# Local attention with stationary values in 64 columns and transposed outputs; first stage with two accumulations ahead of the first gated products

## The chip, the cores and the metric

One core of a Trainium2 chip runs the whole program. TensorE (PE) does the matrix products, VectorE (DVE), ScalarE (ACT) and GpSimd (POOL) the rest, each from an instruction queue of its own, in the order in which the program was written; semaphores are all that ties the queues together. The metric is the device time of one execution in microseconds.

## What is computed

Four layers over `x` of 16 parts of 256 tokens with 256 features, all in float32. Each has a cross attention to a short context and a feed-forward block. Two blocks matter here. The first, of layer 0, adds to a gated product a memory of 1024 experts that is looked up by product keys:

```
q = (hidden_states @ Wq).reshape(b, t, 2, H, RET // 2)
sim = jnp.einsum('btphn,hkpn->pbthk', q, keys)
sc, ix = jax.lax.top_k(sim, KPH)
...
scores, pk = jax.lax.top_k(all_sc, KPH)
w = jnp.einsum('btd,bthkd->bthk', hidden_states, de)
w = jax.nn.silu(w) * jax.nn.softmax(scores, axis=-1)
experts_states = jnp.einsum('bthk,bthkd->btd', w, ue)
mlp = jax.nn.silu(hidden_states @ Wg + bg) * (hidden_states @ Wu + bu) @ Wd + bd
```

The second, of layer 1, is a local transformer of two layers (called a and b in the kernel): 8 heads of 64, windows of 128 tokens, each token looking at its own window and the one before:

```
sim = jnp.einsum('bhwid,bhwjd->bhwij', bq, bk)
sim = jnp.where(mask, -jnp.finfo(sim.dtype).max, sim)
attn = jax.nn.softmax(sim, axis=-1)
out = jnp.einsum('bhwij,bhwjd->bhwid', attn, bv)
...
x = x + o @ wo
```

## The kernel before

The stages run one after the other: L0, L1x, L1f, L2x, L2f, L3. `x` stays in SBUF. The arena is the one large SBUF tensor in which weights and intermediates lie, so nearly all names in the profile read "arena"; lines tell them apart. A product of float32 is two MATMUL instructions in the profile, a transpose is one.

**Stage L0 (`memory`)** goes over the 16 parts. Round i does the feed-forward of part i and the cross attention of part i+2, the latter in rounds 0 to 13. `by_turns` takes one phase (up to a `yield`) of the attention and then one of the feed-forward, on each engine alike, so the order of the queues is fixed by where the `yield`s stand. In a round PE does: queries of the attention (L562), gate and up products of chunks 0 to 7 in pairs (L1900), between them the attention's scores by token (L509, one for each half j of the tokens) and the transposed maxima (L577), then scores by key (L520, L523), the products with the experts' first matrix (L1908), the transposed input of the next part (L379), its queries (L1875), the attention's mixing (L539, L544), the gated product (L1918), transposes and products of the experts' weights (L1927, L1934) and of the next keys (L1884), the attention's output projection (L598), and again L1918, L1927, L1934 for the second half.

DVE: `hidden(m)` is the gated product of a chunk (L2083), `accumulate(j, hh)` picks the experts of head hh for half j and adds them to G (L2116, then L2121 or L2125), `normalise` their sums (L2108, L2110), `combine` multiplies C by G (L2138), `select` finds the top 8 (L2090 to L2103), L735 the maxima of the attention's scores (one for each PSUM bank), L766 and L769 its division, L776 the residual, L351 to L363 the layer norm of the next part (`ln_stats`, `ln_apply`), `add_dve` the residual of the part before (L2143, L2145). ACT: `silu` of a chunk (L2000), `exps` the exponentials of a head (L1985) and of the top 8 (L1980), L658 the attention's exponentials, and copies out of PSUM (L2005, L1970, L1975, L2009). POOL: `sums` adds the two halves of the key scores (L2057), one for each head and half, into a buffer S that `accumulate` of the other half has to have left, and L370 the power for a layer norm.

**Stage L1f (`local`)** has two streams of 8 parts each, x = 0 in banks 0 to 3 and x = 1 in banks 4 to 7. A layer of a stream is a head of 14 phases and a tail of 7. On each engine one phase of stream 0 is followed by one of stream 1, which is 14 phases ahead, so the head of one lies beside the tail of the other. In the head: layer norm and transposes (L363, L2358), q, k and v (L2366), the squares, rotation and scaling (ACT L2514, DVE L2607 to L2623, POOL L2576, L2580), transposes of q and k (L2378), scores (L2389, L2398), masked maxima (L2643), exponentials E with their sums (ACT L2527; token half 0 sees 128 keys and half 1 sees 256), transposes of E into PT (L2414, copied by ACT L2535), products of PT with the values (L2425 for half 0, L2436 for half 1), division by the sums (DVE L2654, L2657), transposes of the result (L2444, copied by L2540). In the tail: output projection (L2454), shift (L2463, L2465), second layer norm (L2675 to L2683), its transposes (L2472), gated block (L2481, ACT L2549, L2558, DVE L2692), second product (L2492), residuals (L2697 to L2705).

The lines that set the order around the change are in `dve_ffn` and `act_ffn` of `memory` and at the end of `pe_head`, `act_head` and `dve_head` of `local`.

## Time and profile before

| | us |
|---|---|
| median of 3 runs | 5241.67 |
| lowest and highest | 5233.12, 5243.03 |
| the profiled execution, its own time | 5238.4 |
| its span, first to last instruction | 5236.6 |
| PE busy (share of the span) | 4337.1 (83%) |
| DVE busy | 2465.4 (47%) |
| ACT busy | 1900.3 (36%) |
| POOL busy | 926.5 (18%) |
| mean granted TensorE clock | 0.89 |

The whole span is one core's work, and no engine is busy throughout, so the table only says that PE is nearest to it. What bounds a stage is read from the waits in that stage and from the order in which they end. Stage L0 takes the span from its start to about 1250 us, L1f that from about 1440 to 3320 us.

### The profile page before, as it was taken

How to read it: one execution, taken by the hardware profiler on the slowest of the kernel's cores; microseconds unless marked ns; L12 is line 12 of the kernel's file. 1: busy time of each engine (PE TensorE's matmuls, PEld its weight loads, DVE VectorE, ACT ScalarE, POOL GpSimd, SP SyncE). 2: the span in 40 equal slices, each digit the busy share in tenths (PEclk: the TensorE clock that was granted, in tenths of full speed). 3: DMA queues.
4: the chain of work that ended last, by engine and by line, in shares of the span. 5: the costliest groups of instructions: out<-in, count | busy, mean ns of one | idle time of the engine just before them, and what ended most of it. 6: DMA issues, size and time to landing. Idle time of an engine off the chain costs nothing.

```text
span 5236.6 us, 72350 instructions
## 1 busy us (share of the span) xinstructions
PE 4337.1 (83%) x24996; PEld 3155.3 (60%) x24996; DVE 2465.4 (47%) x6085; ACT 1900.3 (36%) x3956; POOL 926.5 (18%) x806
## 2 busy tenths in 40 slices
PE   5888898887788888888888888677677788689997
PEld 3666666665556666666666666555455555476665
DVE  2676667674344444444444444477532255431113
ACT  1555455553244434444444444222222233112221
POOL 1222222221022222222222222000000000040004
PEclk7899998998779999999999999788788899689999
DMA  3000000002000000000000000100000102111113
GB/s 103 2 1 1 1 1 1 1 1 75 5 1 1 1 1 1 1 1 1 1 2 1 1 1 1 59 4 4 0 0 0 51 4 73 38 69 37 45 47 109
DMA packets 73849, 97.72 MB, mean 19 GB/s; under 512 B 8044, under 2 KB 62336, under 8 KB 73472
## 3 DMA queue, kind: packets, MB, share of 16 engines
q1 hardware_dynamic: 63648, 74.08, 4.3%
q0 software_dynamic: 6144, 16.79, 1.0%
q10 hardware_dynamic: 3808, 3.67, 0.2%
q8 instruction: 140, 2.29, 0.2%
q14 instruction: 109, 0.89, 0.1%
HBM read 63.31 MB, written 31.20 MB: 18 GB/s over the span
## 4 chain that ended last, share of the span: by engine, by line
PE 50%; issue 26%; DVE 14%; ACT 5%; POOL 4%; DMA 0%; DVEq 0%; ACTq 0%; POOLq 0%; SPq 0%; another core or an unknown queue 0%
PE psum L2366 6%; PE psum L1492 5%; PE psum L2481 4%; PE psum L1900 2%; PE psum L1918 2%; PE psum L1507 2%; DVE arena L766 2%; PE psum L2492 2%; PE psum L1934 2%; PE psum L539 2%; PE psum L598 2%; PE psum L544 2%; ACT arena L2527 2%; POOL small L2580 1%; PE psum L520 1%
## 5 line engine op out<-in xcount | busy, mean ns | idle before, releaser
L2481 PE MATMUL psum<-arena 128*128 128x256 f32 (+1 forms) x1536 | 383.4, 408 | 46.1 <-ACT arena L2549 46.1
L2366 PE MATMUL psum<-arena,hT 128*128 128x512 f32 x768 | 377.2, 645 | 40.2 <-ACT hT L2504 40.2
L2481 PEld LDWEIGHTS psum<-arena 128*128 128x128 f32 (+1 forms) x1536 | 291.0, 194 | 134.2 <-issue 68.4
L2057 POOL TENSOR_TENSOR arena<-arena 128x1024 f32<-128x1024 f32 x128 | 254.5, 2003 | 640.6 <-DVE arena L2116 352.4
L370 POOL TENSOR_TENSOR rstd<-variance,minus_half 128x2 f32<-128x2 f32 x128 | 91.0, 711 | 1350.1 <-DVE variance L356 1350.1
L2366 PEld LDWEIGHTS psum<-arena,hT 128*128 128x128 f32 x768 | 154.7, 209 | 223.9 <-issue 196.4
L2527 ACT ACTIVATE arena<-arena,small 128x256 f32<-128x256 f32 (+1 forms) x512 | 225.0, 443 | 138.4 <-DVE small L2649 138.4
L1492 PE MATMUL psum<-arena 128*128 x568 | 266.9, 592 | 0.0
L1900 PE MATMUL psum<-hT,arena 128*128 128x256 f32 x1024 | 259.0, 412 | 3.8 <-DVE arena L2083 3.8
L2692 DVE SCALAR_TENSOR_TENSOR arena<-psum,cols,arena 128x256 f32<-128x256 f32 x192 | 90.8, 480 | 302.5 <-ACT arena L2558 162.8
L1900 PEld LDWEIGHTS psum<-hT,arena 128*128 128x128 f32 x1024 | 208.4, 207 | 40.8 <-issue 4.7
L2580 POOL TENSOR_TENSOR small<-small,minus_half 128x16 f32<-128x16 f32 x64 | 209.5, 3273 | 127.6 <-DVE small L2610 127.6
L2576 POOL TENSOR_TENSOR arena<-arena 128x256 f32<-128x256 f32 x256 | 179.6, 727 | 277.5 <-ACT arena L2509 276.3
L539 PE MATMUL psum<-arena 77*32 77x256 f32 x1536 | 152.1, 465 | 80.0 <-ACT arena L658 58.3
L766 DVE RECIPROCAL arena<-psum 128x512 f32<-128x512 f32 x48 | 161.1, 3357 | 115.3 <-PE psum L544 114.0
L2492 PE MATMUL psum<-arena 128*128 128x256 f32 (+1 forms) x768 | 190.7, 393 | 0.7 <-DVE arena L2692 0.7
L2125 DVE SCALAR_TENSOR_TENSOR arena<-arena,small 128x1024 f32<-128x1024 f32 x96 | 180.7, 1883 | 3.4
L2607 DVE TENSOR_REDUCE small<-arena 128x16 f32<-128x1024 f32 x64 | 77.7, 1214 | 203.7 <-ACT arena L2514 203.7
L1780 DVE TENSOR_TENSOR arena<-psum,arena 128x512 f32<-128x512 f32 x71 | 49.1, 692 | 263.1 <-PE psum L1492 263.1
L520 PE MATMUL psum<-arena 32*77 32x256 f32 x1536 | 130.7, 410 | 47.0 <-DVE arena L758 23.2
L2116 DVE SCALAR_TENSOR_TENSOR arena<-arena,small 128x1024 f32<-128x1024 f32 x128 | 164.4, 1284 | 0.7 <-ACT arena L1985 0.7
L2492 PEld LDWEIGHTS psum<-arena 128*128 128x128 f32 (+1 forms) x768 | 135.3, 189 | 46.2 <-issue 32.9
(312 smaller groups left out, 9262.1 us busy)
## 6 DMA issues: line engine op xcount, KB each, us to landing
arena<-L_sorted SPq DMA_DIRECT2D x71, 128.0 KB, 2.1
L_sorted_out<-arena SPq DMA_DIRECT2D x71, 128.0 KB, 1.7
L_sorted<-arena SPq DMA_DIRECT2D x17, 512.0 KB, 6.4
arena<-in_ctx SPq DMA_DIRECT2D x64, 77.0 KB
arena<-in_L3f_g SPq DMA_DIRECT2D x9, 512.0 KB, 7.9
arena<-in_L3f_u SPq DMA_DIRECT2D x9, 512.0 KB, 8.0
arena<-in_L3f_d SPq DMA_DIRECT2D x9, 512.0 KB, 8.8
out<-X SPq DMA_DIRECT2D x16, 256.0 KB, 2.6
```

The costliest lines, as they stand in the source:

```text
L520: pe.matmul(psum[0:S2, c0 + r, e * TOK:(e + 1) * TOK], Kd[g, c, e, :], QT[g, c, :], start=True, stop=False)
L539: ins = pe.matmul(psum[32 * r:32 * r + 32, c0, c * TOK:(c + 1) * TOK], V[:, 8 * c + 2 * r + e, :], PT[:, c, r, e, :], start=e == 0, stop=e ...
L766: dve.reciprocal(rden.rearrange("p a b -> p (a b)"), bank(c0 + 1)).then_inc(Bb.free, 1)
L1492: ins = pe.matmul(bank(b), slotsT[t % 2][:, k, :], arena[:, bass.ds(at + (q * KD + k) * FF3, FF3)], start=k == 0, stop=k == KD - 1)
L1900: ins = pe.matmul(psum[:, b, q * TOK:(q + 1) * TOK], wt[n][:, k, m * P:(m + 1) * P], hT[:, k, :], start=k == 0, stop=k == KD - 1)
L2057: pool.tensor_tensor(S[hh], x, y, ALU.add).then_inc(S_l.ready, 1)
L2125: dve.scalar_tensor_tensor(G[j], E[hh % 2], rz[:, j, hh:hh + 1], G[j], ALU.mult, ALU.add, accum_out=left[:, j, 0:1] if last else None).the ...
L2366: ins = pe.matmul(bank(c0 + c), hT[:, k, j * P:(j + 1) * P], wt["wqkv"][:, k, c * INNER:(c + 1) * INNER], start=k == 0, stop=k == KD - 1)
L2481: ins = pe.matmul(psum[0:M, c0 + c, 0:TOK], wt["w1"][:, k, at + m * P:at + m * P + M], hsT[:, k, :], start=k == 0, stop=k == KD - 1)
L2492: ins = pe.matmul(psum[:, c0, j * D:(j + 1) * D], hid[0:M, m, j * P:(j + 1) * P], wt["w2"][0:M, m, :], start=m == 0, stop=m == NHC - 1)
L2527: ins = act.activation(Pj[j][:, hh, :], Pj[j][:, hh, :], ACT.Exp, scale=QK_SCALE, bias=nmax[:, j, hh:hh + 1], accum_out=den[:, j, hh:hh + 1])
L2580: pool.tensor_tensor(rn[:, j, :], ssq[:, j, :], minus_half[:, 0:2 * WH], ALU.pow).then_inc(rn_l.ready, 1)
```

## The change

Three things move in stage L0. On DVE, `normalise` and two accumulations of half 0 come ahead of the products `hidden(0)` and `hidden(1)`, and `add_dve` ahead of `hidden(2)`. On ACT, the exponentials of head 2 of half 0 come one phase sooner, and those of half 1 one phase later (behind the attention's exponentials and the copies of the queries). And the layer norm of the next part waits for two fewer events of its PSUM bank. In L1f the shares are formed before the product with the values: DVE multiplies E by the reciprocal of its sum. The values are now the stationary operand, 64 columns of a head at a time, the even heads in the upper and the odd heads in the lower half of the output's partitions, so that the product comes out transposed and ACT copies it to where the output projection reads it. The transposes of the result and the division behind the product are gone.

```diff
-        def ln_apply(self, dve, s, i, src, use="T"):
+        def ln_apply(self, dve, s, i, src, use="T", later=0):
...
-            dve.wait_ge(self.bank.ready, self.bank.n(s, i, use))
+            dve.wait_ge(self.bank.ready, self.bank.n(s, i, use) - later)
@@ act_ffn
             silu(0)
             silu(1)
+            exps(act, i, 0, (2,))
             yield
             silu(2)
             silu(3)
-            exps(act, i, 0, (2,))
             yield
...
-            exps(act, i, 1, (0, 1))
             yield
             if more:
                 queries_act(act, i + 1)
-            exps(act, i, 1, (2, 3))
+            exps(act, i, 1, range(PH))
             yield
@@ dve_ffn
+            normalise(dve, i, 0, step)
+            accumulate(dve, i, 0, 0, step)
+            accumulate(dve, i, 0, 1, step)
             hidden(dve, i, 0)
             hidden(dve, i, 1)
-            normalise(dve, i, 0, step)
-            accumulate(dve, i, 0, 0, step)
-            yield
+            yield
+            if not first:
+                add_dve(dve, i - 1)
             hidden(dve, i, 2)
             hidden(dve, i, 3)
-            if not first:
-                add_dve(dve, i - 1)
-            accumulate(dve, i, 0, 1, step)
             yield
...
-                ln_apply(dve, sf, i + 1, X[:, i + 1])
+                ln_apply(dve, sf, i + 1, X[:, i + 1], later=2)
@@ pe_head
+                def mix(j, blocks):
+                    free(pe, j, i, f"O{j}{L}")
+                    for m in range(NI):
+                        for kb in range(blocks):
+                            for odd in range(2):
+                                hh = 2 * m + odd
+                                ins = pe.matmul(psum[odd * WD:(odd + 1) * WD, c0 + j, m * P:(m + 1) * P],
+                                                v[:, kb, hh * WD:(hh + 1) * WD], PT[:, blocks * hh + kb, :],
+                                                start=kb == 0, stop=kb == blocks - 1)
+                                if m == NI - 1 and kb == blocks - 1:
+                                    ins.then_inc(b[j].ready if odd else even_l.ready, 1)
-                pe.wait_ge(E_l.ready, E_l.n(s, i, "0" + L) + 1)
+                pe.wait_ge(share_l.ready, share_l.n(s, i, "0" + L) + 1)
                 turn(0)
                 turn(1)
                 yield
...
-                for hh in range(WH):
-                    ins = pe.matmul(psum[:, c0, hh * WD:(hh + 1) * WD], PT[:, hh, :], v[:, 0, hh * WD:(hh + 1) * WD], start=True, stop=True)
-                pe.wait_ge(E_l.ready, E_l.n(s, i, "1" + L) + 1)
+                mix(0, 1)
+                pe.wait_ge(share_l.ready, share_l.n(s, i, "1" + L) + 1)
                 for g in (2, 3, 4, 5):
                     turn(g)
                 yield
...
-                for hh in range(WH):
-                    for kb in range(2):
-                        ins = pe.matmul(psum[:, c0, hh * WD:(hh + 1) * WD], PT[:, 2 * hh + kb, :], v[:, kb, hh * WD:(hh + 1) * WD],
-                                        start=kb == 0, stop=kb == 1)
-                for j in range(NT):
-                    taken(pe, 0, i, f"O{j}{L}")
-                    free(pe, 1 + j, i, f"o{j}{L}")
-                    for m in range(NI):
-                        ins = pe.transpose(psum[:, c0 + 1 + j, m * P:(m + 1) * P], o[:, j, m * P:(m + 1) * P], ident)
+                mix(1, 2)
@@ dve_head
-                yield
                 for j in range(NT):
                     dve.wait_ge(E_l.ready, E_l.n(s, i, f"{j}{L}") + 1)
                     dve.reciprocal(rden[:, j, :], den[:, j, :]).then_inc(dve_steps, step.one())
                     dve.wait_ge(dve_steps, step.done)
-                    ready(dve, 0, i, f"O{j}{L}")
-                    dve.tensor_tensor(o[:, j, :].rearrange("p (h d) -> p h d", d=WD), bank(c0).rearrange("p (h d) -> p h d", d=WD),
-                                      rden[:, j, :].unsqueeze(2).broadcast_to([P, WH, WD]), ALU.mult).then_inc(b[0].free, 1)
+                    dve.tensor_tensor(Pj[j], Pj[j], rden[:, j, :].unsqueeze(2).broadcast_to([P, WH, (j + 1) * P]),
+                                      ALU.mult).then_inc(share_l.ready, 1)
                     yield
```

ACT in a round of L0, from the copies of the products with the experts' first matrix (L2005) on, before and then now:

```order
L2005 ACTIVATE arena<-psum 128x512 x4
L386 ACTIVATE hT<-psum 128x512
L1980 ACT_TABLE_LOAD
L1980 ACTIVATE small<-small 128x32
L1985 ACTIVATE arena<-arena,small 128x1024 x2
L658 ACTIVATE arena<-psum 77x512 x4
L1970 ACTIVATE arena<-psum 128x512 x2
L1985 ACTIVATE arena<-arena,small 128x1024 x2
```

```order
L2005 ACTIVATE arena<-psum 128x512 x4
L386 ACTIVATE hT<-psum 128x512
L658 ACT_TABLE_LOAD
L658 ACTIVATE arena<-psum 77x512 x4
L1970 ACTIVATE arena<-psum 128x512 x2
L1980 ACTIVATE small<-small 128x32
L1985 ACTIVATE arena<-arena,small 128x1024 x4
```

The attention's exponentials (L658) and the copies of the queries (L1970) went ahead of L1980 and L1985.

DVE at the start of a round of L0, before and then now (lines from here on are one or a few lower in the new code: L2082 is L2083, L2115 is L2116, L2120 is L2121, L2124 is L2125):

```order
L2083 SCALAR_TENSOR_TENSOR arena<-psum,cols,arena 128x256
L2082 REGISTER_ALU
L2083 SCALAR_TENSOR_TENSOR arena<-psum,cols,arena 128x256
L2107 ISA
L2108 TENSOR_REDUCE small<-small 128x4
L2110 RECIPROCAL small<-small 128x4
L2116 SCALAR_TENSOR_TENSOR arena<-arena,small 128x1024
L2121 TENSOR_SCALAR arena<-arena,small 128x1024
```

```order
L2107 TENSOR_REDUCE small<-small 128x4
L2109 RECIPROCAL small<-small 128x4
L2114 ISA
L2115 SCALAR_TENSOR_TENSOR arena<-arena,small 128x1024
L2120 TENSOR_SCALAR arena<-arena,small 128x1024
L2114 REGISTER_ALU
L2115 SCALAR_TENSOR_TENSOR arena<-arena,small 128x1024
L2124 SCALAR_TENSOR_TENSOR arena<-arena,small 128x1024
L2082 SCALAR_TENSOR_TENSOR arena<-psum,cols,arena 128x256 x2
```

The two hidden products went behind the sums and two accumulations; the maxima of the attention's scores (L735) follow in both.

DVE in L1f where the head of stream 0 meets the head of stream 1, from the squares of stream 1 on, before and then now (L2605, L2608, L2610, L2617, L2621 are L2607, L2610, L2612, L2619, L2623 of before, L2651 is L2654):

```order
L2607 TENSOR_REDUCE small<-arena 128x16
L2610 TENSOR_SCALAR small<-small 128x16
L2612 TENSOR_TENSOR arena<-arena 128x512 x2
L2653 REGISTER_ALU
L2654 RECIPROCAL small<-small 128x8
L2344 REGISTER_ALU
L2657 TENSOR_TENSOR arena<-psum,small 128x512
L2606 REGISTER_ALU
L2607 TENSOR_REDUCE small<-arena 128x16
```

```order
L2651 RECIPROCAL small<-small 128x8
L2653 TENSOR_TENSOR arena<-arena,small 128x1024
L2604 REGISTER_ALU
L2605 TENSOR_REDUCE small<-arena 128x16
L2608 TENSOR_SCALAR small<-small 128x16
L2610 TENSOR_TENSOR arena<-arena 128x512 x2
L2650 REGISTER_ALU
L2651 RECIPROCAL small<-small 128x8
L2653 TENSOR_TENSOR arena<-arena,small 128x2048
L2604 REGISTER_ALU
L2605 TENSOR_REDUCE small<-arena 128x16
```

The division (L2657) left its place behind the product with the values; a multiplication by the shares (L2653) stands one phase earlier, and the second is twice as wide as the first.

## Rows read from the trace of the kernel before

**Rows 1.** Busy time by stretch, L0 and L1f; stretch, length, busy by engine, clock.
```profile
118.20:1146.00 1027.80, 900.79 (x5508) 682.57 (x5507) 700.75 (x1442) 519.37 (x761) 258.85 (x157) 0.92 0.00 1
1514.00:3266.00 1752.00, 1524.15 (x7684) 1106.28 (x7683) 769.61 (x2346) 755.30 (x1913) 401.89 (x350) 0.92 0.00 1
```
**Rows 2.** Waits of PE in 118 to 1146 us; total, times, longest.
```profile
PE psum L539 <- ACT arena L658: 45.2, 14, 3.3
PE psum L577 <- DVE arena L735: 40.5, 14, 3.6
PE psum L509 <- DVE arena L735: 28.0, 14, 2.2
```
**Rows 3.** One line, L562, 110 to 1150 us; count, duration, first and last start.
```profile
L562 PE MATMUL psum<-hT,arena x112: 379/379/382, 118.2 to 1074.4; 128*128 128x256 f32 x112
```
**Rows 4.** Timeline of ACT in one round; start, length, line, [idle before, releaser].
```profile
673.56 0.23 ACT L1980 ACTIVATE small<-small 128x32 f32<-128x32 f32 x1 [3.49 <-DVE small L2103]
```
**Rows 5.** Timeline of DVE in the same round.
```profile
642.79 2.50 DVE L2121 TENSOR_SCALAR arena<-arena,small 128x1024 f32<-128x1024 f32 x1
...
659.24 0.48 DVE L2083 SCALAR_TENSOR_TENSOR arena<-psum,cols,arena 128x256 f32<-128x256 f32 x1 [0.80 <-ACT arena L2000]
...
664.26 0.74 DVE L363 TENSOR_SCALAR h<-X,moments,rstd 128x256 f32 x2 [3.38 <-PE psum L1908]
664.91 1.28 DVE L2116 SCALAR_TENSOR_TENSOR arena<-arena,small 128x1024 f32<-128x1024 f32 x1
...
685.70 3.36 DVE L766 RECIPROCAL arena<-psum 128x512 f32<-128x512 f32 x1
689.16 0.69 DVE L769 TENSOR_TENSOR arena<-psum,arena 128x512 f32<-128x512 f32 x1
```
**Rows 6.** Timeline of POOL in the same round.
```profile
642.84 1.90 POOL L2057 TENSOR_TENSOR arena<-arena 128x1024 f32<-128x1024 f32 x1 [16.17 <-DVE arena L2116]
...
691.39 7.49 POOL L2057 TENSOR_TENSOR arena<-arena 128x1024 f32<-128x1024 f32 x4 [19.76 <-ACT arena L1975]
```
**Rows 7.** Timeline of PE in the same round.
```profile
696.92 1.89 PE L598 MATMUL psum<-arena 128*128 128x256 f32 x8
```
**Rows 8.** Busy time and granted clock behind two waits of PE; columns as in rows 1.
```profile
676.70:686.90 10.20, 9.95 (x73) 5.88 (x74) 9.88 (x12) 4.57 (x8) 0.00 (x0) 0.50 0.03 8
2513.10:2516.50 3.40, 3.40 (x9) 2.69 (x10) 0.00 (x0) 3.40 (x15) 0.00 (x0) 0.50 0.02 5
```
**Rows 9.** Timeline of PE in L1f, head of stream 0.
```profile
2485.30 1.89 PE L2425 MATMUL psum<-arena 128*128 128x64 f32 x16
2487.03 1.95 PE L2414 MATMUL psum<-consts,arena 128*128 128x128 f32 x16
2489.79 3.79 PE L2436 MATMUL psum<-arena 128*128 128x64 f32 x32 [0.81 <-ACT arena L2535]
...
2496.83 1.09 PE L2378 MATMUL psum<-consts,arena 128*128 128x128 f32 x8 [1.81 <-DVE arena L2623]
```
**Rows 10.** Timeline of PE at full clock: products in four column groups, in turn.
```profile
1115.61 0.64 PE L539 MATMUL psum<-arena 77*32 77x256 f32 x8
1116.05 0.64 PE L544 MATMUL psum<-arena 77*32 77x256 f32 x8
```
**Rows 11.** Timeline of DVE in L1f, head of stream 0.
```profile
2483.62 0.19 DVE L2654 RECIPROCAL small<-small 128x8 f32<-128x8 f32 x1
...
2495.47 1.22 DVE L2623 TENSOR_TENSOR arena<-arena,small 128x1024 f32<-128x1024 f32 x1
```
**Rows 12.** Timeline of PE in L1f, head of stream 1 beside the tail of stream 0.
```profile
2518.17 1.04 PE L2414 MATMUL psum<-consts,arena 128*128 128x128 f32 x8
...
2522.50 1.89 PE L2425 MATMUL psum<-arena 128*128 128x64 f32 x16
```
**Rows 13.** Timeline of DVE in the same stretch.
```profile
2518.55 0.88 DVE L2692 SCALAR_TENSOR_TENSOR arena<-psum,cols,arena 128x256 f32<-128x256 f32 x2 [6.69 <-ACT arena L2558]
...
2522.79 0.48 DVE L2692 SCALAR_TENSOR_TENSOR arena<-psum,cols,arena 128x256 f32<-128x256 f32 x1 [1.24 <-PE psum L2481]
```

28 lines of the change are left out of this document (12 added, 16 removed).

## The prediction

> **What bounds the kernel now.** I read the stretches first [rows 1]: in L0 PE is busy 88% of its stretch and in L1f 87%, and DVE 68% and 44%. So PE sets the pace, and what it lacks are single waits, each ended by another engine. In L0 there are three in each of the 14 rounds that hold an attention [rows 2]: before the mixing L539 (for ScalarE's exponentials L658), and before L577 and L509 (both for DVE's maxima L735). Their totals make 113.7 us, 8.1 a round; in the round that I follow they are near their longest, 3.3, 3.5 and 2.2, sum 9.0 us. The clock matters as well: behind the wait at L539 it is granted at 0.50, that is 1.2 GHz, for 10.2 us of work [rows 8], which then costs 5.1 us more than at 2.4 GHz. A round takes 73.4 us: L562 starts first at 118.2 us and in its 14th round at about 1072.8 (the last MATMUL of that block, at 1074.4 us, less the block's own 1.6), and there are 13 distances between [rows 3]. Then I read why each wait ends when it does, from the timelines of one round (634.9 to 707.8 us, 72.9 us long).
>
> **L0: the three waits go.** L658 stood behind L1980, which idled 3.49 us for DVE's `select` [rows 4] and then took two heads with it. Now L658 comes first, and its scores are ready when PE ends L523. ScalarE is done with it about when PE ends the queries, so the 3.3 us go. The maxima L735 stood behind `accumulate(0,0)` and `(0,1)` on DVE. These now run in time that DVE spent idle before its first hidden product, since the exponentials of heads 0 and 1 were made at the end of the round before. They cost there what they cost here, about 8 us with two of GpSimd's additions in between: a plain pass of this kind is 0.75 to 1.3 us, but L2121 took 2.50 us where it lay beside L2057, which took 1.90 [rows 5, 6]. So the two hidden products come about 2 us later than now, still before PE wants their bank or L509 wants its maxima. The moved exponential of head 2 adds nothing to ScalarE (same number of passes and table loads). 3.5 + 2.2 us go too, and with the wait at L539 gone the 5.1 us of low clock.
>
> **L0: what is late next.** PE would reach the attention's output projection L598, now at 696.92 [rows 7], 9.0 + 5.1 = 14.1 us sooner, at 682.8. L598 needs L769 from DVE, now done at 689.16 + 0.69 = 689.85 us, with 7 us to spare. From L2116 at 664.91 to there DVE is busy without a pause for 24.9 us [rows 5]. How much sooner does that run start? The hidden product before it (659.24) comes 5.0 us sooner, not 5.7, since silu 6 and 7 now wait for ScalarE. The norm L363 no longer waits 3.38 us for PE, but for GpSimd's power and then one of its additions, so its end, and the run, comes 5.7 us sooner. And the run gets longer: GpSimd's four additions for the next part (7.49 us) start at 691.39, 5.5 us before L598 [rows 6, 7], and move with PE to 677.3, while the accumulations of half 1, which end just before L766 at 685.70, move only to 680.0. Two additions get in, one between each two DVE passes, 2 x 1.9 = 3.8 us. L769 ends at 689.85 - 5.7 + 3.8 = 687.95 and L598 starts at 688.1: 8.8 us sooner than now, with a new wait of 5.3 us. Such a wait is followed by low clock (3.4 to 10.2 us of it behind waits of 3.3 us [rows 8]): between 1.7 and 5.1 us; I take 2.2, near the lower end, as dense products follow. Gain per round 8.8 - 2.2 = 6.6 us, x 14 = **92 us**. Rounds 14 and 15 have no attention, and I take nothing there.
>
> That a DVE pass over two SBUF operands and a GpSimd addition exclude each other is what the 2.50 us of L2121 beside the 1.90 us of L2057 show [rows 5, 6]. The Trainium skill, SBUF — State Buffer, section "Who interferes with whom", says the same as a rule: the shared port pair is an exclusive lock, and the loser blocks fully. Without it, the new wait would be 1.5 us and the gain twice as large (rival 1).
>
> **L1f: prices.** Removed per layer and stream: two divisions of 0.69 us on DVE and 8 transposes on PE (about 1 us). Added: two DVE multiplications in SBUF. L2623 has the same form at 1024 elements and took 1.22 us [rows 11], so the first costs 1.2, and the second, 2048 wide, between 2.3 (fixed part once) and 2.45; I take 2.3. The new products stream 128 columns against 64 stationary ones. PE now needs 1.73 us for the 16 MATMULs of L2425 [rows 9], 108 ns each. If two halves of the columns run side by side, 54 ns each: in four column groups, 8 MATMULs of 256 columns take 0.44 us, 55 ns each, a quarter of the 216 that one takes alone [rows 10]. The other end is 108, no gain. I take 55, the nearest row: 0.9 instead of 1.7 us and 1.8 instead of 3.6.
>
> The Trainium skill, TensorE: Matmul & The Clock Gate, section "The mechanism" of Part 3, speaks against this: it lets weight loads overlap running products only where the row group differs, and both halves here use all rows. By it the new products would take about as long as the old (rival 2). Rows 10 differ from it: there all rows are shared too.
>
> **L1f: the head of stream 0.** DVE's reciprocal at 2483.62 is followed by the wide multiplication, 2483.85 to 2486.15; PE has ended the first product at 2486.2. So the transposes start at 2486.4 instead of 2487.03 [rows 9], and the second product, 2.76 us behind them as now, ends at 2491.0. DVE no longer stands waiting for that product before it rotates stream 1: today L2657 ends at about 2494.2, and L2619 and L2623 (1.2 each) follow it until 2496.7. Now they follow the squares and the first half of the rotation, some 3.6 us of DVE work behind the multiplication (2486.15), so at 2489.8, and end at 2492.3. L2378 starts at 2492.5 instead of 2496.83: **4.3 us** less.
>
> **L1f: the head of stream 1.** Here the multiplications stand behind two hidden products each (L2692). The first pair starts at 2518.55 and ends at 2519.4 [rows 13], the multiplication at 2520.8, and the transposes that started at 2518.17 start at 2521.0: a new wait of 2.8 us, 2.6 on the mean (where the clock is low, PE is later anyway). The second: L2692 at 2522.79, multiplied by 2525.7, transposes 3.4 us behind the start of the first product instead of 1.7 [rows 12]: +1.7. The second product gives 1.8 back. The removed transposes give 1.3 back in one layer of two; in the other PE then waits for a layer norm anyway. Sum +1.85. Both: -4.3 + 1.85 = -2.45 us, x 15 = 37 us less (the 16th of each has no neighbour: its longer chain and its saved work cancel). Against it, low clock: behind a wait of 3.3 us stand 3.4 us at 0.50 [rows 8], which cost 1.7; I charge both new waits (2.6 and 2.5 us) with half of that, 1.7 x 15 = 26 us. Leaves **11 us**, between 37 less and 15 more.
>
> **Sum.** 92 + 11 = 103 us less than the profiled execution's 5238.4, so 5135; the median of the runs is 3 us above that execution: 5138 us. The likeliest case alone spans 5095 to 5165 (its two clock terms).
>
> **Rivals.** (1) *No collision with GpSimd.* If the additions come after the accumulations, or give way, L598 starts 12.6 us sooner and no low clock follows: 14 x 12.6 = 176, with L1f 5242 - 187 = 5055. For: the overlap is 2.7 us, and its two ends hang on many steps. Against: GpSimd waits for nothing but the copy L1975. (2) *Column halves don't overlap.* Then L1f loses 1 us in the first head and 1.8 in the second: 2.8 x 15 = 42, so 5180. (3) *All four additions get in*, and the new wait is 9 us: 14 x 2.8 = 39, so 5192. (4) *Slower than before*: the multiplications bind L1f. Each second one stands on the path in both heads, so d us instead of 2.3 cost 2(d - 2.3) a layer. That eats the 103 us from d = 5.7 on; at 6.5 us the kernel takes 5265. For: POOL's L2576 reads SBUF close to it in the head of stream 0. Against: L2576 is 2.8 us a time, and absent in the head of stream 1. (5) *The exponentials don't get ahead*: ScalarE or a bank holds L658 as before, and the new wait takes the place of the old one at once: 5238, no change.
>
> **Chances.** Forecast 0.55, (1) 0.17, (2) 0.08, (3) 0.13, (4) 0.04, (5) 0.03. The range 5050 to 5200 takes in the first four. A measurement of this kernel tells 0.2% (10 us) from no change. Faster by more 0.93, within 0.03, slower 0.04.
>
> **What would show it.** In L0 the waits at L539, L577 and L509 below 0.5 us; a wait of 4 to 6 us at L598 for L769; accumulations of half 1 at 3 us beside L2057; a round of 66 us (60 by rival 1, 70 by rival 3). In L1f: new products in 0.9 and 1.8 us; multiplications of 1.2 and 2.3 us; two waits of PE for the multiplication in the head of stream 1, hardly any in that of stream 0; L2378 still waiting, for 1.5 us; a layer 1 us shorter than 116, and a granted clock at or below 0.92. If the new products take 1.7 and 3.6 us, or no wait stands at L598, the forecast is wrong in that step.

## The result, and the profile after

The changed kernel takes 5078.59 us (median of 4 runs, 5072.55 to 5083.31) against 5237.66 us for the kernel before (4 runs; the first three of them gave the 5241.67 us above): a ratio of 0.9697, 95% interval 0.9682 to 0.9713. That is 159 us less, where the forecast had 103: 5138 us, range 5050 to 5200. It lies in the range, but outside the 5095 to 5165 us that the forecast gave to its likeliest case alone. The profiled execution has a span of 5078.7 us against 5236.6.

Cut by stage: L0 ends 105.1 us sooner (first start of L929, the first product of L1x: 1252.1 before, 1147.0 after), L1x adds 0.2 (first start of the products for q, k and v, L2366, now L2365: 1442.0 and 1336.7), L1f is 53.2 us shorter (from there to the last start of the products behind the gated block, L2492, now L2490: 1888.2 and 1835.0), and all behind it takes 0.6 us more. The forecast had 92 and 11.

The windows view, kernel before: first the 13 rounds of L0 from the first L562 to the 14th, then L1f, then its three parts: the start, the middle (29 distances between the first products of the layers), and the end. At the start and at the end one stream is in part alone. Columns are those of rows 1.

```profile
118.20:1072.80 954.60, 834.55 (x5098) 631.03 (x5097) 650.62 (x1341) 480.91 (x706) 239.75 (x147) 0.92 0.00 1
1442.00:3330.20 1888.20, 1630.01 (x8123) 1184.87 (x8124) 811.56 (x2486) 800.73 (x2028) 420.45 (x367) 0.91 0.00 1
1442.00:1555.40 113.40, 93.22 (x362) 62.20 (x363) 45.03 (x138) 47.72 (x119) 31.12 (x27) 0.78 0.00 1
1555.40:3218.90 1663.50, 1440.72 (x7299) 1048.92 (x7298) 730.52 (x2248) 718.97 (x1829) 375.82 (x329) 0.92 0.00 1
3218.90:3330.20 111.30, 96.06 (x464) 73.75 (x464) 36.00 (x100) 34.04 (x80) 13.51 (x12) 0.88 0.00 1
```

The same stretches of the changed kernel:

```profile
120.90:971.90 851.00, 783.35 (x5099) 597.15 (x5098) 714.22 (x1346) 477.00 (x706) 254.13 (x148) 0.97 0.00 1
1336.70:3171.70 1835.00, 1519.28 (x7867) 1064.61 (x7868) 886.25 (x2486) 800.10 (x2028) 423.22 (x367) 0.91 0.00 1
1336.70:1438.90 102.20, 81.50 (x354) 51.82 (x354) 50.28 (x141) 47.47 (x119) 31.27 (x27) 0.84 0.00 1
1438.90:3070.00 1631.10, 1353.34 (x7067) 950.10 (x7066) 796.91 (x2248) 718.90 (x1829) 378.44 (x329) 0.91 0.00 1
3070.00:3171.70 101.70, 84.44 (x448) 62.68 (x448) 39.05 (x98) 33.73 (x80) 13.51 (x12) 0.93 0.00 1
```

The first row of each set is the account of L0. PE has the same instructions (5098 and 5099), so the 51.2 us by which it is busy less can only be the clock, 0.92 to 0.97. Length less busy is what it stands still: 120.1 us before, 67.7 after, 52.4 less. Half of the gain in L0 is clock and half is waits. In L1f the clock is 0.91 in both, PE is busy 110.7 us less (256 transposes fewer, and shorter products), and it stands still 57.5 us more (258.2 to 315.7). Its parts differ. In the middle the clock is lower than before: the trace's record of the clock has 259 us at 0.50 there before and 297 us after, and half of PE's busy time in them, which is what they cost, goes from 104 to 115 us. At the two ends together it has 78 us before and 46 us after, which cost 30 and 16 us.

The waits of PE in L0 (118 to 1035 us) that answer to rows 2. There are no waits for ScalarE or DVE at L539, L577 or L509 in the list, which goes down to 0.8 us in total; L509 stands there once only, with 3.7 us in the first round, ended by nothing that the profile shows:

```profile
PE psum L491 <- DVE arena L766: 52.5, 13, 4.1
PE psum L1927 <- ACT arena L2009: 9.6, 14, 0.7
```

One round of the changed kernel, 648.0 to 712.7 us. First PE at the new wait (it answers to rows 7), then DVE's chain up to it (rows 5) and GpSimd's additions beside it (rows 6):

```profile
699.20 1.30 PE L491 MATMUL psum<-arena 128*77 128x256 f32 x4 [4.06 <-DVE arena L766]
```

```profile
670.15 2.21 DVE L363 TENSOR_SCALAR h<-X,moments,rstd 128x256 f32 x2 [0.93 <-POOL rstd L370]
672.28 1.27 DVE L2115 SCALAR_TENSOR_TENSOR arena<-arena,small 128x1024 f32<-128x1024 f32 x1
...
691.29 2.81 DVE L2124 SCALAR_TENSOR_TENSOR arena<-arena,small 128x1024 f32<-128x1024 f32 x1
...
694.33 1.55 DVE L2131 TENSOR_TENSOR arena<-arena,small 128x1 f32<-128x1 f32 x1
695.80 3.35 DVE L766 RECIPROCAL arena<-psum 128x512 f32<-128x512 f32 x1
```

```profile
690.31 9.27 POOL L2056 TENSOR_TENSOR arena<-arena 128x1024 f32<-128x1024 f32 x4 [11.32 <-ACT arena L1975]
```

From 672.28 DVE has no pause until L769 ends at 699.9. L2131 works on one element for each partition and takes 1.55 us, beside a GpSimd addition; with no addition beside it, it takes 0.16 us (e6, below).

L1f, head of stream 0 (answers to rows 9) and head of stream 1 (rows 12), PE:

```profile
2467.64 1.09 PE L2423 MATMUL psum<-arena 128*64 128x128 f32 x16
2468.66 2.00 PE L2413 MATMUL psum<-consts,arena 128*128 128x128 f32 x16
2471.56 1.97 PE L2423 MATMUL psum<-arena 128*64 128x128 f32 x32 [0.90 <-ACT arena L2533]
2474.99 1.09 PE L2377 MATMUL psum<-consts,arena 128*128 128x128 f32 x8 [1.46 <-DVE arena L2621]
...
2499.10 1.09 PE L2413 MATMUL psum<-consts,arena 128*128 128x128 f32 x8 [2.19 <-DVE arena L2653]
...
2506.82 2.00 PE L2413 MATMUL psum<-consts,arena 128*128 128x128 f32 x16 [2.15 <-DVE arena L2653]
```

DVE at the multiplications by the shares, one of each width, and the hidden product ahead of the first of stream 1:

```profile
2466.09 2.29 DVE L2653 TENSOR_TENSOR arena<-arena,small 128x2048 f32<-128x2048 f32 x1
...
2496.72 0.88 DVE L2689 SCALAR_TENSOR_TENSOR arena<-psum,cols,arena 128x256 f32<-128x256 f32 x2 [6.68 <-ACT arena L2556]
...
2497.74 1.23 DVE L2653 TENSOR_TENSOR arena<-arena,small 128x1024 f32<-128x1024 f32 x1
```

### The profile page after: what moved, and what is told of

Same layout as the page of the kernel before. It is cut to its first block, busy times and chain, and to the rows that moved or that the text cites. A ratio compares the mean times of both kernels' runs of the same rounds, so it can differ in the third digit from the quotient of the medians.

```text
span 5078.7 us, 71689 instructions
## 1 busy us (share of the span) xinstructions
PE 4179.0 (82%) x24740; PEld 2998.1 (59%) x24740; DVE 2611.6 (51%) x6085; ACT 1897.1 (37%) x3956; POOL 943.3 (19%) x806
## 4 chain that ended last, share of the span: by engine, by line
PE 45%; issue 29%; DVE 15%; POOL 5%; ACT 5%; DMA 0%; DVEq 0%; SPq 0%; POOLq 0%; ACTq 0%; another core or an unknown queue 0%
PE psum L2365 6%; PE psum L1492 5%; PE psum L2479 4%; DVE arena L766 3%; PE psum L1507 2%; PE psum L2490 2%; PE psum L1900 2%; PE psum L598 2%; ACT arena L2525 2%; PE psum L539 2%; DVE arena L2124 2%; POOL small L2578 2%; PE psum L544 1%; PE psum L520 1%; PE psum L1464 1%
## 5 line engine op out<-in xcount | busy, mean ns | idle before, releaser
L2479 PE MATMUL psum<-arena 128*128 128x256 f32 (+1 forms) x1536 | 404.2, 424 | 44.5 <-ACT arena L2547 44.5
L2365 PE MATMUL psum<-arena,hT 128*128 128x512 f32 x768 | 379.5, 649 | 39.7 <-ACT hT L2502 39.7
L2479 PEld LDWEIGHTS psum<-arena 128*128 128x128 f32 (+1 forms) x1536 | 307.8, 206 | 137.5 <-issue 66.3
L2056 POOL TENSOR_TENSOR arena<-arena 128x1024 f32<-128x1024 f32 x128 | 271.6, 2136 | 430.5 <-DVE arena L2115 245.5
L2365 PEld LDWEIGHTS psum<-arena,hT 128*128 128x128 f32 x768 | 156.4, 211 | 224.9 <-issue 220.5
L1900 PE MATMUL psum<-hT,arena 128*128 128x256 f32 x1024 | 236.9, 385 | 5.9 <-DVE arena L2082 5.9
L766 DVE RECIPROCAL arena<-psum 128x512 f32<-128x512 f32 x48 | 161.0, 3354 | 120.1 <-PE psum L544 120.1
L1900 PEld LDWEIGHTS psum<-hT,arena 128*128 128x128 f32 x1024 | 192.7, 192 | 36.5 <-DVE arena L2082 7.1
L2124 DVE SCALAR_TENSOR_TENSOR arena<-arena,small 128x1024 f32<-128x1024 f32 x96 | 202.1, 2105 | 3.4
L2490 PE MATMUL psum<-arena 128*128 128x256 f32 (+1 forms) x768 | 191.4, 394 | 0.7 <-DVE arena L2689 0.7
L2605 DVE TENSOR_REDUCE small<-arena 128x16 f32<-128x1024 f32 x64 | 77.9, 1217 | 201.4 <-ACT arena L2512 201.4
L2115 DVE SCALAR_TENSOR_TENSOR arena<-arena,small 128x1024 f32<-128x1024 f32 x128 | 171.8, 1342 | 11.0 <-ACT arena L1985 11.0
L2413 PE MATMUL psum<-consts,arena 128*128 128x128 f32 x768 | 108.8, 297 | 71.8 <-DVE arena L2653 71.8
L539 PE MATMUL psum<-arena 77*32 77x256 f32 x1536 | 137.3, 431 | 33.6 <-DVE arena L758 14.5
```

Source lines behind the costliest of these rows:

```text
L539: ins = pe.matmul(psum[32 * r:32 * r + 32, c0, c * TOK:(c + 1) * TOK], V[:, 8 * c + 2 * r + e, :], PT[:, c, r, e, :], start=e == 0, stop=e ...
L766: dve.reciprocal(rden.rearrange("p a b -> p (a b)"), bank(c0 + 1)).then_inc(Bb.free, 1)
L1900: ins = pe.matmul(psum[:, b, q * TOK:(q + 1) * TOK], wt[n][:, k, m * P:(m + 1) * P], hT[:, k, :], start=k == 0, stop=k == KD - 1)
L2056: pool.tensor_tensor(S[hh], x, y, ALU.add).then_inc(S_l.ready, 1)
L2124: dve.scalar_tensor_tensor(G[j], E[hh % 2], rz[:, j, hh:hh + 1], G[j], ALU.mult, ALU.add, accum_out=left[:, j, 0:1] if last else None).the ...
L2365: ins = pe.matmul(bank(c0 + c), hT[:, k, j * P:(j + 1) * P], wt["wqkv"][:, k, c * INNER:(c + 1) * INNER], start=k == 0, stop=k == KD - 1)
```

## The experiments

All times are medians, each kernel beside runs of the kernel before in the same set (5236.7 to 5239.8 us). "After" is the changed kernel, 5079 us.

| run | us | against after |
|---|---|---|
| e1 L0's change alone | 5127.2 | +49 |
| e2 L1f's change alone | 5191.6 | +113 |
| e3 division ahead of the last accumulation | 5023.9 | -55 |
| e4 multiplications by the shares one phase sooner | 4977.0 | -102 |
| e5 column halves not in turn | 5108.4 | +30 |
| e6 GpSimd's additions later | 5030.4 | -48 |
| e7 ScalarE's order back | 5114.7 | +36 |
| e8 e3 and e4 together | 4924.2 | -154 |
| e9 DVE's order back | 5222.2 | +144 |
| e10 the norm waits in full | 5083.1 | +5 |
| e11 one pass more over the shares | 5199.4 | +121 |
| e12 e8, and a copy ahead of exponentials | 4899.9 | -179 |

### e1 and e2: the two parts apart

e1 takes only the parts of the diff in `ln_apply` and `memory`, e2 only those in `local`.

> The kernel before with the change of stage L0 alone; L1f as before. Theory (the two parts add up, and each stage keeps what it gained): L0 and what lies ahead of it end 105 us sooner, L1f keeps its 1888 us, so about 5133 us. Rival (the part of L1f's gain that lies at the two ends of that stage, 21 of 53 us, comes from how the clock stands when the stage begins, and so from the shorter L0): L1f is some 20 us shorter here too, 5113 us, with less than the 51 us at a granted clock of 0.50 that the kernel before has in its first 57 us of L1f.

> The kernel before with the change of stage L1f alone; L0 as before. Theory (L1f's gain is all its own): L1f takes 1835 us in place of 1888, so about 5185 us, and the first layer of stream 1, which runs alone, is 10 us shorter as it is in the changed kernel. Rival (its ends profited from the shorter L0): 5206 us, with 1856 us in L1f.

Measured 5127.2 us (-109 against the kernel before, runs from 5116 to 5137) and 5191.6 us (-45). The sum, 155 us, is within 5 us of the whole; with the spread of e1's runs, 21 us, a sum this close is in part luck. L1f is 1888.3 us long in e1 and 1839.7 in e2. The start of L1f, in the windows of e1 and then of e2:

```profile
1341.30:1454.70 113.40, 93.35 (x362) 62.22 (x363) 44.95 (x138) 47.71 (x119) 31.69 (x27) 0.78 0.00 1
```

```profile
1445.30:1547.50 102.20, 82.09 (x370) 52.68 (x370) 50.90 (x141) 48.29 (x121) 32.75 (x28) 0.85 0.00 1
```

The 11.2 us at the start of L1f, and the better clock there, belong to L1f's own change: e1, which comes to L1f 101 us sooner, has nothing of them. The rivals of both runs fall by the length of L1f. Their total times alone would not do: e1's median lies 6 us from its theory and 14 us from its rival, less than its runs differ by.

### e3 and e6: what makes the new wait at L491

e3 puts the attention's division between the third and the fourth accumulation of half 1:

```diff
-            for hh in range(PH):
+            for hh in range(PH - 1):
                 accumulate(dve, i, 1, hh, step)
             yield
+            accumulate(dve, i, 1, PH - 1, step)
             combine(dve, i, 1, step)
```

e6 leaves DVE's order and holds GpSimd back:

```diff
             if more:
+                pool.wait_ge(C_l.ready, C_l.n(sf, i, "t1") + 1)
                 sums(pool, i + 1, 0)
```

> The changed kernel, with the last of the four accumulations of half 1 moved behind the attention's division on DVE (L766, L769 come between the third and the fourth). Theory: PE's new wait at L491 (4.05 us a round) is for DVE's order alone, so it goes, and with it the 3.4 us at 0.50 that follow it in 11 of 14 rounds (1.7 us): 5.7 us x 14 = 80, so 4999 us, a round of 59 us, and no wait over 1 us in its place. Rival A (DVE is the bound of a round): the moved accumulation delays the product C by G, and PE waits for it at L1927 of the second half by about as much, 5060 to 5079 us. Rival B (the low clock comes for another reason than this wait): 4.05 x 14 = 57 only, 5022 us.

> The changed kernel, with GpSimd's four additions for the next part of L0 held back until DVE's product C by G of the second half (L2137) is done, so that none lies beside the accumulations of half 1. Theory (two of DVE's operations there, L2124 with 2.81 in place of 1.29 and L2131 with 1.55 in place of 0.16 us, are longer for GpSimd's additions alone): they go back to 1.29 and 0.16, DVE's chain ends 2.9 us sooner, and PE's wait at L491 falls from 4.05 to 1.1 us: 2.9 x 14 = 41 us, and up to 1.7 x 14 = 24 us more if no low clock follows the shorter wait: 5014 to 5038 us. Rival (the passes are longer for themselves, or GpSimd then comes too late for the exponentials of the next part): 5079 us or more.

e3: 5023.9 us, 25 us above the 4999 of its theory and within 2 us of its rival B (5022, only the wait goes and the low clock stays). The trace decides against rival B. The round falls from 64.7 to 60.5 us. The windows row of its 13 rounds, and PE's two small waits that stand in a round now:

```profile
122.40:916.80 794.40, 763.97 (x5099) 579.40 (x5098) 717.43 (x1344) 478.76 (x705) 245.55 (x147) 1.00 0.00 1
```

```profile
669.58 0.66 PE L1927 MATMUL psum<-consts,arena 128*128 128x128 f32 x4 [0.45 <-DVE arena L2137]
...
683.71 1.99 PE L1900 MATMUL psum<-hT,arena 128*128 128x256 f32 x8 [0.83 <-DVE arena L2082]
```

The clock is full, so PE is busy another 19.4 us less for the same instructions; the wait of 4.05 us is gone, and 1.3 us of new waits take some of it back. So the low clock did go with the wait, and what the theory missed is the new waits: 4.05 + 1.5 - 1.3 = 4.2 us a round. That rival B has the right total is chance.

e6: 5030.4 us, inside its 5014 to 5038. In its waits of PE:

```profile
PE psum L491 <- DVE arena L766: 16.9, 13, 1.3
```

and in its DVE timeline, where L2125 and L2132 are L2124 and L2131 of after:

```profile
656.28 1.29 DVE L2125 SCALAR_TENSOR_TENSOR arena<-arena,small 128x1024 f32<-128x1024 f32 x1
...
657.80 0.16 DVE L2132 TENSOR_TENSOR arena<-arena,small 128x1 f32<-128x1 f32 x1
```

Both are back at their plain durations although nothing but GpSimd's start was changed. So the additions cost DVE's chain 1.52 + 1.39 = 2.9 us, and the wait at L491 fell by 2.7 to 2.8. That is the collision of the forecast, shown. PE is also busy 19.5 us less in the 13 rounds (783.4 to 763.9), at a clock of 1.00: behind a wait of 1.3 us no low clock follows here. The time of e6 is what the forecast's rival 1 (no collision) stands for; it had 5055 us for it, and the runs have 25 us less.

### e7, e9, e10: which part of L0's change does what

```diff
 e7, act_ffn
+            exps(act, i, 1, (0, 1))
             yield
             if more:
                 queries_act(act, i + 1)
-            exps(act, i, 1, range(PH))
+            exps(act, i, 1, (2, 3))
 e9, dve_ffn: the order of the kernel before up to accumulate(0, 1)
 e10
-                ln_apply(dve, sf, i + 1, X[:, i + 1], later=2)
+                ln_apply(dve, sf, i + 1, X[:, i + 1])
```

> The changed kernel with ScalarE's exponentials of half 1, heads 0 and 1, put back to where they were, ahead of the attention's exponentials. Theory (the wait at L539 was for this order alone): PE waits at L539 again, now for about 5.9 us, since DVE's selection ends at 681.1 in a round in which PE reaches L539 at 680.7 and two heads and one bank row of exponentials stand behind it; the wait at L491 goes in its place (4.05 us). A round is 2 to 4 us longer with the low clock behind the longer wait: 5105 to 5135 us. Rival (ScalarE has slack, and the accumulations' move on DVE alone cleared L539): no wait at L539, 5079 us.

> The changed kernel with DVE's order at the start of a round in L0 put back: hidden products 0 and 1 first, then the sums and the accumulations of heads 0 and 1, and the residual behind hidden product 3. Theory (this order alone cleared the waits at L577 and L509, and the collisions with GpSimd's additions came with it): PE waits at L509 and L577 again, 5.7 us in all; DVE's chain starts 5.7 us later and is 2.9 us shorter, so the wait at L491 shrinks to about 1.2 us: 2.8 x 14 = 39 us, and up to 24 us for the low clock that follows the wait at L577: 5118 to 5142 us. Rival (the waits at L509 and L577 hung on ScalarE, whose order stays new): 5079 us.

> The changed kernel with the layer norm of the next part waiting for its PSUM bank's earlier uses in full again. Theory (in the changed kernel the bank's product, the second half of L1908, ends at about 671.3 us, only 1.1 us behind the start of L363 at 670.15, and L363 then misses the addition of GpSimd that it now lies beside): 0 to 1.2 us a round, 5079 to 5095 us. Rival (all of the 3.4 us that L363 waited for L1908 before comes back on DVE's chain): 5126 us.

e7, 5114.7 us: as expected the wait changes its place, from L491 to L539. It is 3.5 us and not the expected 5.9, but stretches at 0.50 go with it, of 13.7 us in 8 of the 13 rounds and of 6.8 or 10.2 us in the others. Its waits and one such stretch:

```profile
PE psum L539 <- ACT arena L658: 45.5, 13, 3.5
```

```profile
698.20:711.90 13.70, 12.31 (x78) 7.70 (x79) 13.28 (x14) 5.71 (x10) 0.00 (x0) 0.50 0.02 6
```

The wait is shorter than the one it replaces, and such a round is 68.3 us instead of 64.7 for its clock alone (half of 12.3 us busy is 6.2 us, against about 1.7 in after). On the mean of 13 rounds PE is busy 3.4 us more (828.2 us in all against 783.4) and stands still 0.5 us less.

e9, 5222.2 us, missed by 80: without DVE's order the other two moves of L0 do harm. e2, which has none of the three, takes 5191.6 us, 31 us less, and a round of e9 is 74.5 us on the mean where the kernel before has 73.4. Its waits, and ScalarE where I had seen no tie:

```profile
PE psum L577 <- DVE arena L735: 62.3, 14, 5.7
PE psum L491 <- DVE arena L766: 48.5, 13, 3.7
PE psum L509 <- DVE arena L735: 28.1, 14, 2.3
```

```profile
645.89 1.15 ACT L1985 ACTIVATE arena<-arena,small 128x1024 f32<-128x1024 f32 x1 [3.26 <-DVE arena L2120]
```

The exponential of head 2 writes the buffer of head 0, so it waits until accumulation 0 has read it; now it stands ahead of silu 2, and silu 2 and 3, the hidden products and the maxima behind them wait too (4.5 us a round at L577, where rows 2 have 2.9). L539 is not among its waits: the new order of ScalarE keeps it away even here. And GpSimd's additions follow PE's stream, so the collision stayed and the wait at L491 with it. The expectation had both of these wrong. The edits on DVE and on ScalarE are one move in two queues.

e10, 5083.1 us (5064.9 to 5087.4): no difference that can be told. The row of L363:

```profile
671.15 1.00 DVE L363 TENSOR_SCALAR h<-X,moments,rstd 128x256 f32 x2 [2.14 <-PE psum L1908]
```

It starts 1.2 us later in its round and is 1.2 us shorter, since it has escaped GpSimd's addition (2.21 us in after). The runs of e10 span 22 us, so a gain or loss of a few microseconds would not be seen; what is seen is that the eased wait of the norm is not where the 109 us of L0 come from.

### e5: do two column halves run side by side?

```diff
-                    for m in range(NI):
-                        for kb in range(blocks):
-                            for odd in range(2):
+                    for odd in range(2):
+                        for m in range(NI):
+                            for kb in range(blocks):
```

> The changed kernel with one loop order turned in L1f's products of the shares with the values: all even heads (the first 64 columns and output partitions) first, then all odd ones, in place of even and odd in turn. The same MATMULs, the same operands. Theory (the 57 ns of one product come from two neighbours in different column halves running side by side): neighbours now lie in the same half, so 16 of them take 1.7 us and 32 take 3.5 us again, as the products of before did, and the kernel takes 2.8 us x 15 more: about 5120 us, between 5100 and 5125 as a wait for DVE's rotation (1.5 us) hides a part. Rival (a product with 64 stationary columns takes 57 ns by itself, in whatever order): no change, 5079 us.

5108.4 us, and PE's timeline in the head of stream 1:

```profile
2522.91 1.58 PE L2423 MATMUL psum<-arena 128*64 128x128 f32 x16
...
2531.56 3.28 PE L2423 MATMUL psum<-arena 128*64 128x128 f32 x32
```

The same 32 MATMULs take 3.28 us when neighbours lie in the same half and 1.97 us when they alternate; from one start to the next that is 98 and 55 ns (113 in the kernel before, with its 64 columns streamed). The 16 of half 0 take 1.58 us for 1.09, 87 ns each. The rival falls; it is the alternation, not the width of 64, that makes them short. 30 us and not 42 are lost, for two reasons: in one half the new products are still somewhat shorter than those of before (1.8 us more a head than after, where rival 2 has 2.6), and a part of it disappears in waits. In L1f PE is busy 51 us more than in after (1570.5 us) and stands still 20 us less (296.1).

The Trainium skill, TensorE: Matmul & The Clock Gate, section "The mechanism" of Part 3, lets a weight load overlap running products only where the row group differs. The prediction took from it that the new products would be as long as the old. All rows are shared here, and 55 ns against 98 do not agree with that for two column halves.

### e4 and e11: the multiplications by the shares

e4 drops the `yield` between the maxima of half 1 and the first multiplication, and adds one at the end of the head:

```diff
                     dve.tensor_scalar(nmax[:, j, :], mx[:, j, :], -QK_SCALE, ...)
-                    yield
+                    if j == 0:
+                        yield
```

e11 adds one pass ahead of the signal of the second:

```diff
+                    if j:
+                        ins.then_inc(dve_steps, step.one())
+                        dve.wait_ge(dve_steps, step.done)
+                        ins = dve.tensor_tensor(Pj[j], Pj[j], Pj[j], ALU.max)
                     ins.then_inc(share_l.ready, 1)
```

> The changed kernel, with DVE's multiplications by the shares (L2653) in L1f each one phase sooner: the first right behind the maxima of half 1, the second where the first stood, behind the first two hidden products of the other stream. Theory: in the head of stream 1 the exponentials are ready when DVE stands idle before its first hidden products, so PE's two waits for the multiplications (2.19 and 2.15 us, 62 us in all) go and nothing else comes late: 62 us, and up to 26 us of low clock: 4990 to 5017 us. Rival (PE then reaches the next wait, for the hidden products or for the copies of the transposed shares, sooner, and stands there): half of it, about 5048 us.

> The changed kernel with one more pass of DVE over the 2048 shares of half 1 in L1f (the maximum of each with itself, which changes nothing), between the multiplication and its signal: 2.3 us more in each head. Theory (the second multiplication stands on the path in both heads, as the forecast's rival 4 has it): 2.3 us in the head of either stream, 4.6 us x 15.5 = 71 us, and up to 25 us of low clock behind the longer waits: 5150 to 5175 us, with PE's wait at L2413 in the head of stream 1 up from 2.15 to 4.4 us and that at L2377 in the head of stream 0 from 1.5 to 3.8 us. Rival (one head has slack): 5115 us or less.

Both effects are larger than expected: e4 is 13 to 40 us below the 4990 to 5017 of its theory, e11 is 24 to 49 us above its 5150 to 5175. L1f of e4, then of e11, in the windows view:

```profile
1339.00:3074.90 1735.90, 1488.89 (x7867) 1046.10 (x7868) 888.74 (x2486) 797.66 (x2028) 449.44 (x367) 0.92 0.00 1
```

```profile
1338.10:3291.60 1953.50, 1575.96 (x7867) 1112.95 (x7868) 968.56 (x2518) 806.99 (x2028) 455.09 (x367) 0.88 0.00 1
```

PE's instructions are those of after (1835.0 us, busy 1519.3, still 315.7). In e4 it stands still 247.0 us, 68.7 less, and is busy 30.4 less; in e11 it stands still 377.5, 61.8 more, and is busy 56.7 more. So each microsecond of wait carries 0.4 (e4) to 0.9 us (e11) of clock with it. In e11 PE waits 4.5 us in the head of stream 1, as expected. In the head of stream 0 the longer wait is not at L2377 but sooner, 2.5 us at the transposes for the second product, and the wait of 1.46 us at L2377 is gone for it. So stream 0 pays about 1 us of waiting a head and not 2.3.

In e4 the two waits of L2413 are gone (62.3 us in the middle of L1f in after), and its rival falls with them. DVE did the first multiplication while it stood idle for ScalarE:

```profile
2324.59 1.23 DVE L2654 TENSOR_TENSOR arena<-arena,small 128x1024 f32<-128x1024 f32 x1
...
2330.61 0.48 DVE L2691 SCALAR_TENSOR_TENSOR arena<-psum,cols,arena 128x256 f32<-128x256 f32 x1 [4.80 <-ACT arena L2556]
```

### e8 and e12: better versions

e8 joins e3 and e4. e12 adds one move on ScalarE in stream 0 of L1f:

```diff
-                for j in range(NT):
+                for now in (((0,), (1,)) if x else ((), (0, 1))):
+                    for j in now:
```

> The changed kernel with both moves that gained in the first set: the last accumulation of half 1 behind the division in L0 (-55 us alone), and the multiplications by the shares one phase sooner in L1f (-102 us alone). Theory (the stages add up, as the two halves of the change did): 5079 - 157 = 4922 us, within 8. Rival (the 36 us by which the second gained more than its two waits came from how L1f was entered): up to 36 us less gain, 4958 us.

> The kernel with both moves that gained (the last accumulation behind the division in L0, the multiplications by the shares one phase sooner in L1f), and one more move on ScalarE in L1f: in stream 0 the exponentials of half 0 come one phase later, and so behind the copy of the transposed input (L2502) of stream 1, for which PE waits 2.97 us at L2365 in each layer. Theory (the copy stands behind eight exponentials of 0.39 us for the order alone, and the first multiplication by the shares has 4 to 6 us to spare there): that wait goes, 41 us, and up to 25 us of low clock with it: 4858 to 4883 us. Rival (PE stands instead behind the copies of q, k and v, which still follow all sixteen exponentials): 4910 to 4925 us, no change against the kernel with the two moves (4924).

e8: 4924.2 us, ratio to the kernel before 0.9397 (0.9384 to 0.9410); the expected 4922. e12: 4899.9 us, 0.9356 (0.9343 to 0.9369), 24 us below e8; the theory had 41 to 66 and the rival none. PE's waits in L1f of e8, and then of e12:

```profile
PE psum L2366 <- ACT hT L2503: 41.3, 14, 3.0
...
PE psum L2378 <- DVE arena L2622: 19.9, 15, 1.8
```

```profile
PE psum L2378 <- DVE arena L2623: 40.5, 21, 3.0
...
PE psum L2366 <- ACT arena L2508: 12.8, 7, 1.8
```

The wait for the copy went, and its time came back: in part for the copies of q, k and v, as the rival had it (12.8 us), mostly at the next wait for DVE's rotation (20.6 us more), and at L2480 for ScalarE (35.4 us in e8, 49.4 in e12). PE stands still as long as in e8 (249 us in both). What was gained there, 15 us, is clock, in the windows of e8 and e12 over the same part:

```profile
1282.00:3015.70 1733.70, 1484.94 (x7867) 1044.02 (x7868) 889.48 (x2486) 797.49 (x2028) 448.90 (x367) 0.93 0.00 1
```

```profile
1279.50:2997.90 1718.40, 1469.22 (x7868) 1035.35 (x7868) 921.91 (x2486) 792.75 (x2028) 489.24 (x367) 0.94 0.00 1
```

## Why the prediction was right, and where it was short

The mechanism is shown, and the number was short: 103 us forecast, 159 measured. Of the 56 us that are missing, about 13 lie in L0 and 42 in L1f. By the total alone the measured 5079 us are nearer to rival 1 (5055) than to the forecast (5138); that it is the forecast's case is read from the waits and from e6.

- **The three waits of rows 2 go, and their low clock.** Right. e7 and e9 bring them back, each with its own part of the change. The clock term was read from one round: 10.2 us at 0.50 behind L539. It is 10.2 us in 7 of the 13 rounds and 6.8 in 6. Left out were another 3.4 us at 0.50 behind the wait at L577 or L509, in 12 of the 13 rounds (the one that I followed is the exception), as in this row. They went too:

```profile
581.10:584.50 3.40, 3.40 (x10) 2.69 (x9) 2.69 (x3) 1.95 (x3) 0.00 (x0) 0.51 0.00 0
```

- **DVE's chain 5.7 us sooner.** Right to 0.1: L2115 starts 24.3 us into the round; L2116 started 30.0 into it.
- **The collision with GpSimd, and a new wait.** Right in kind, and e6 shows the cause. Two additions cost DVE 2.9 us and not 3.8, since GpSimd loses too (its four take 9.27 us for the 7.49 of rows 6). So PE waits 4.05 and not 5.3 us. The place was wrong: the prediction has this wait at L598 for L769 and calls a missing wait there a sign of being wrong in that step. It stands one product sooner, at L491, for L766, and only in the last such round at L598 (5.9 us). The collisions too were put in the wrong place in part: only one accumulation of half 1 is long (2.81 us), the other loss falls on L2131. And the row that the prediction rests it on, L2121, is no pass over two SBUF operands: it reads one tensor and one number for each partition. L2125 in the same round is such a pass; it takes 3.03 us from 650.17 beside an addition of 1.90 us from 650.21, and 1.29 alone. The conclusion stands.
- **Sum for L0.** Forecast a gain of 6.6 us a round; measured 13 distances of 73.4 and 65.5 us, 8.0. Of the 1.4 us missing, 0.3 are waits (4.0 for 3.7) and 1.0 clock (3.9 for 2.9). That the waits come so close is in part luck: the prediction took out the 9.0 us of the round that it followed, where the mean is 8.1, and put in 5.3 for the new wait, where it is 4.0; the two errors cancel.
- **L1f's prices.** Right: multiplications of 1.23 and 2.29 us (1.2 and 2.3), products of 55 ns from start to start, so 0.9 and 1.8 us for 16 and 32 of them (the same; the views have 1.09 and 1.97, as the last one's 0.27 us lies in them in full), L2378 waiting 1.46 us (1.5). From the start of the first product to that of L2378 is 7.35 us where it was 11.53: 4.2 for 4.3.
- **Head of stream 1.** Right in both places: transposes later by 2.76 us (2.8) and 1.66 us (1.7), seen from the blocks ahead of them. The waits themselves are 2.19 and 2.15 us.
- **The layer.** The middle of L1f, 29 distances or 14.5 layers of both streams, fell from 1663.5 to 1631.1 us, 2.2 us a layer with its clock. The forecast had 2.45 without the clock and 0.7 with it. Without the clock it is 3.0: 32.4 us and the 11 us that the clock took. Where the 0.5 us more come from was not taken apart.
- **The 26 us of low clock charged to the new waits.** This is the term of L1f that was most wrong. In the middle 11 us came and not 26 (259 us at 0.50 before, 297 after; the clock 0.92 and 0.91), and over the whole of L1f none (337 and 343 us), since the ends gave 14 us back. I charged the new waits and gave nothing for the stretches that were moved or shortened with the old ones. e11 shows that the charge is real where a wait grows and nothing goes.
- **The two ends of L1f** were to cancel; they gave 11.2 and 9.6 us, 21 of the 42 us missing in L1f. PE stands still as long there as before (20.2 and 20.7 us at the start, 15.2 and 17.3 at the end). It is busy 11.7 and 11.6 us less: shorter products, the transposes that are gone, and clock (0.78 to 0.84 at the start, 0.88 to 0.93 at the end). Counted as half of PE's busy time at 0.50, the clock is 9 us of this at the start and 5 at the end; why it rose there was not tried. For the start, e1 and e2 show that this is the local change's own.
- **The rivals.** (1) falls with the wait at L491 and e6: without the collision the kernel is 48 us faster than it is. (3) falls too, since two additions get in and not four. (2) falls with e5: products in turn would have cost 30 us, not 42. (4), a longer multiplication: its price of 2(d - 2.3) a layer is too low by the clock; 2.3 us more took 121 us, not 71. An estimate from these 121 us: it would have eaten the whole 159 us at about d = 5.3 us (2.3 + 159/121 x 2.3), where the forecast has 5.7 for a gain of 103. (5), L658 held as before, did not come, and it is ScalarE's order that excluded it: the wait at L539 is there in e7 and not in e9. But e9 shows another way to nearly the same time (5222 us): DVE's order left as it was.

## What to carry to other kernels

Price a wait of TensorE with its clock: in this kernel each microsecond of waiting that came or went took 0.4 to 1 us more with it in L0 of the change, e3, e4, e6 and e11. It is no fixed rate: in the middle of L1f the change added 55 us of waiting and 11 us of clock, 0.2 for each, and in e12 waits that only moved to other places gave 15 us by the clock alone. When an operation is moved ahead on one queue, look at what it waits for on the others: here the accumulations and the exponential that reuses their buffer pay only together. And after a change that opens a new wait, read what the releasing engine does ahead of it; two such readings (e3, e4) brought as much again as the change itself.

## What the runs showed of the hardware that I had not expected

- One element for each partition can cost 1.55 us: L2131, a DVE instruction with two operands in SBUF, beside a GpSimd addition; 0.16 us without one (e6). The Trainium skill, SBUF — State Buffer, section "Who interferes with whom", has whoever issues first hold the shared pair for the whole instruction and the other block fully. The trace agrees: the addition beside L2131 ends at 695.86 us and L2131 at 695.88. The addition had itself lost to L2124 before, and took 2.88 us instead of 1.90.
- A reciprocal of DVE that reads PSUM is not touched: L766 takes 3.35 us beside the additions and 3.36 in rows 5 without.
- Two products in different column halves, over the same rows, take 55 ns each in turn and 87 to 98 ns in a row (e5).
- What follows a wait is not fixed by its length: 3.4 us at 0.50 behind 4.05 us of waiting at L491, 13.7 us with 3.5 us at L539 in e7, and 10.2 or 6.8 us with the same wait at L539 in different rounds of the kernel before. What sets it was not tried.
